# Two scans over all heads and half-width sums in VectorE's attention loop

## What was changed

The running maximum is taken by two scans over all four heads at once, one backwards along the edges and one forwards, over buffers that lie head by head with 16 places each, and over a `links` buffer that ScalarE fills for each group; eight min and max operations over growing distances and four scans of one head each go. Each of the 13 sums is done as two of half the columns. VectorE's waits on itself are for constant values of a semaphore that it clears at the end of each group, and `updated` rises by 2 in a group, from the last step alone, and not by 15.

```diff
-        self.group_updates = {GAT: self.steps + 1, PNA: 2 * self.steps}[kind]
+        self.group_updates = {GAT: 2, PNA: 2 * self.steps}[kind]
...
+        links_all = sb("links", [P, SLOTS * H * 16 + 1])
...
                     nc.scalar.copy(src_win[:, z, 0:p.steps], src_i[:, at]).then_inc(src_rdy, 1)
+                    if p.kind == GAT:
+                        nc.scalar.copy(links[:, z, :, 1:15], keep[:, 1, at].unsqueeze(1).broadcast_to([P, H, p.steps]))
                     nc.scalar.copy(keep_win[:, z, :, 0:p.steps], keep[:, :, at]).then_inc(keep_rdy, 1)
...
-                        act.wait_ge(small, rnd * (GAT_SMALL * SLOTS) + (p.small0 + GAT_SMALL * s + 16))
+                        act.wait_ge(logits_rdy, rnd * (GAT_LOGITS * SLOTS) + (p.logits0 + GAT_LOGITS * (s + 1)))
...
@@ -1422,62 +1412,59 @@
                     dve.wait_ge(keep_rdy, rnd * SLOTS + (p.groups0 + s + 1))
                     kw = keep_win[:, s, :, :]
                     if p.kind == GAT:
-                        s0 = p.small0 + GAT_SMALL * s
-                        sat = rnd * (GAT_SMALL * SLOTS)
-
                         def after(n):
-                            dve.wait_ge(small, sat + (s0 + n))
+                            dve.wait_ge(chained, n)
 
                         edges = bass.ds(rnd * (SLOTS * p.steps) + s * p.steps, p.steps)
 
-                        e = e_b[:, 0:p.steps, :]
-                        v.tensor_tensor(e, rows[:, :, GATW:GATW + H], ad_lane[:, edges, :], ALU.add).then_inc(small, 1)
+                        def flat(a):
+                            return a.rearrange("p h k -> p (h k)")
+
+                        def by_edge(a):
+                            return a.rearrange("p h k -> p k h")
+
+                        e, m = e_b[:, :, 1:15], m_b[:, :, 1:15]
+                        chain_of = links_all[:, 64 * s:64 * s + 65]
+                        v.tensor_tensor(by_edge(e), rows[:, :, GATW:GATW + H], ad_lane[:, edges, :], ALU.add).then_inc(chained, 1)
                         after(1)
-                        v.scalar_tensor_tensor(e, e, NEG_SLOPE, e, ALU.mult, ALU.max).then_inc(small, 1)
-
-                        frm = e_b
-                        for i in range(4):
-                            far = 2 ** i
-                            n = p.steps + 1 - far if i == 0 else p.steps - far
-                            linked = spans[i][:, bass.ds(rnd * (SLOTS * p.steps) + s * p.steps, n)]
-                            after(2 + 2 * i)
-                            v.tensor_tensor(far_b[:, 0:n, :], frm[:, far:far + n, :], over_heads(linked, H),
-                                            ALU.min).then_inc(small, 1)
-                            after(3 + 2 * i)
-                            v.tensor_tensor(top_b[:, 0:n, :], frm[:, 0:n, :], far_b[:, 0:n, :], ALU.max).then_inc(small, 1)
-                            frm = top_b
-                        after(10)
-
-                        for h in range(H):
-                            v.tensor_tensor_scan(m_b[:, 1:15, h], kw[:, 1, :], top_b[:, :, h], m_b[:, 0, h:h + 1],
-                                                 ALU.min, ALU.max).then_inc(small, 1)
-                        after(14)
-
-                        v.scalar_tensor_tensor(d_b[:, 0, :], m_b[:, 0, :], kw[:, 1, 0:1], m_b[:, 1, :],
-                                               ALU.min, ALU.subtract).then_inc(small, 1)
-                        v.tensor_tensor(d_b[:, 1:15, :], e, m_b[:, 1:15, :], ALU.subtract).then_inc(small, 1)
+                        v.scalar_tensor_tensor(e, e, NEG_SLOPE, e, ALU.mult, ALU.max).then_inc(chained, 1)
+                        after(2)
+
+
+                        v.tensor_tensor_scan(flat(top_b[:])[:, ::-1], chain_of[:, 1:65][:, ::-1], flat(e_b[:])[:, ::-1], 0.0,
+                                             ALU.min, ALU.max).then_inc(chained, 1)
+                        after(3)
+                        v.tensor_copy(top_b[:, :, 0], m_b[:, :, 14]).then_inc(chained, 1)
+                        after(4)
+                        v.tensor_tensor_scan(flat(m_b[:]), chain_of[:, 0:64], flat(top_b[:]), 0.0,
+                                             ALU.min, ALU.max).then_inc(chained, 1)
+                        after(5)
+
+                        v.scalar_tensor_tensor(d_b[:, :, 0], top_b[:, :, 0], kw[:, 1, 0:1], m_b[:, :, 1],
+                                               ALU.min, ALU.subtract).then_inc(logits_rdy, 1)
+                        v.tensor_tensor(d_b[:, :, 1:15], e, m, ALU.subtract).then_inc(logits_rdy, 1)
 
                     if type(rnd) is not int or rnd > 0 or s >= ROWS_SLOTS:
                         dve.wait_ge(rows_out[r], rnd * (SLOTS // ROWS_SLOTS * 16) + (p.rows0 + s // ROWS_SLOTS * 16))
                     if p.kind == GAT:
-                        v.tensor_copy(state[:, :, GATW:GATW + H], m_b[:, 1:15, :]).then_inc(small, 1)
-                        after(15)
-                        v.tensor_copy(m_b[:, 0, :], m_b[:, 14, :]).then_inc(small, 1)
+                        v.tensor_copy(state[:, :, GATW:GATW + H], by_edge(m)).then_inc(chained, 1)
                         dve.wait_ge(exp_rdy, rnd * SLOTS + (p.exps0 + s + 1))
                         for_heads = rows[:, :, 0:GATW].rearrange("p k (h c) -> p k h c", h=H)
-                        v.tensor_tensor(for_heads, for_heads, over_heads(cw_p[:, 1:15, :], HC), ALU.mult).then_inc(small, 1)
-                        after(GAT_SMALL)
+                        v.tensor_tensor(for_heads, for_heads, over_heads(by_edge(cw_p[:, :, 1:15]), HC), ALU.mult).then_inc(chained, 1)
                         dve.wait_ge(updated, at + n0)
                         v.tensor_tensor(state[:, 0, 0:GATW].rearrange("p (h c) -> p h c", h=H),
                                         prev[0][:, 0:GATW].rearrange("p (h c) -> p h c", h=H),
-                                        over_heads(cw_p[:, 0, :], HC), ALU.mult).then_inc(updated, 1)
-                        dve.wait_ge(updated, at + (n0 + 1))
+                                        over_heads(cw_p[:, :, 0], HC), ALU.mult).then_inc(chained, 1)
+                        after(8)
                         v.tensor_tensor(state[:, 0, 0:GATW], state[:, 0, 0:GATW], rows[:, 0, 0:GATW],
-                                        ALU.add).then_inc(updated, 1)
+                                        ALU.add).then_inc(chained, 1)
                         for k in range(1, p.steps):
-                            dve.wait_ge(updated, at + (n0 + k + 1))
-                            v.scalar_tensor_tensor(state[:, k, 0:GATW], prev[k][:, 0:GATW], kw[:, 0, k:k + 1],
-                                                   rows[:, k, 0:GATW], ALU.mult, ALU.add).then_inc(updated, 1)
+                            for z, f in enumerate((slice(0, GATW // 2), slice(GATW // 2, GATW))):
+                                after(9 if k == 1 else 9 + 2 * (k - 1) - 1 + z)
+                                v.scalar_tensor_tensor(state[:, k, f], prev[k][:, f], kw[:, 0, k:k + 1],
+                                                       rows[:, k, f], ALU.mult, ALU.add
+                                                       ).then_inc(chained if k < p.steps - 1 else updated, 1)
+                        dve.sem_clear(chained)
                     else:
                         dve.wait_ge(sq_rdy, rnd * (2 * SLOTS) + 2 * (s + 1))
                         for k in range(p.steps):
```

More of the change, by code:

```diff
@@ L27 @@
 BT = 5
-GAT_SMALL = 19
+GAT_LOGITS = 2
 ROWS_SLOTS = 2
@@ L66, in __init__ @@
         self.splits0 = b.splits0 + (5 if b.by_pe else 0) if b else 0
-        self.small0 = b.small0 + (GAT_SMALL * b.groups if b.kind == GAT else 0) if b else 0
+        self.logits0 = b.logits0 + (GAT_LOGITS * b.groups if b.kind == GAT else 0) if b else 0
         self.exps0 = b.exps0 + (b.groups if b.kind == GAT else 0) if b else 0
@@ L151, in build @@
         dst_i = sb("dst_i", [P, LANE], I32)
-        keep_all = sb("keep", [P, 2, LANE + 1])
-        keep = keep_all[:, :, 0:LANE]
+        keep = sb("keep", [P, 2, LANE])
         fresh = sb("fresh", [P, LANE], BF16)
@@ L189, in build @@
         eps = sb("eps", [P, 2])
[L190 to L195, removed]
+        e_b = sb("e_b", [P, H, 16])
+        top_b = sb("top_b", [P, H, 16])
+        m_b = sb("m_b", [P, H, 16])
+        d_b = sb("d_b", [P, H, 15])
+        links_all = sb("links", [P, SLOTS * H * 16 + 1])
         ad_first = sb("ad_first", [P, TW])
@@ L213, in build @@
         psC = [psY[0], psY[1], psL, psZ]
-        cw_p = psH[:, 0:15 * H].rearrange("p (k h) -> p k h", h=H)
+        cw_p = psH[:, 0:15 * H].rearrange("p (h k) -> p h k", h=H)
+        links = links_all[:, 0:SLOTS * H * 16].rearrange("p (s h k) -> p s h k", h=H, k=16)
         ring = big[:, 0:SIDE]
@@ L293, in build @@
         assert NT * (2 * TW + D) <= GMAX and NT * 4 * D + 8 * P + BT * D <= SIDE and NT * 4 * D <= ABUF
-        spans = [keep_all[:, 1, 1:LANE + 1], dst_i[:].bitcast(BF16)[:, 0:LANE],
```

(8 more changed lines are left out.)

## What the kernel has to compute

```python
def _gat_layer(h, src, dst, Ws, Wd, a_s, a_d, bias):     # H = 4 heads, C = 32
    xs = (h @ Ws).reshape(N, H, C)
    xd = (h @ Wd).reshape(N, H, C)
    alpha_s = jnp.sum(xs * a_s, axis=-1)
    alpha_d = jnp.sum(xd * a_d, axis=-1)
    e = alpha_s[src] + alpha_d[dst]
    e = jax.nn.leaky_relu(e, NEG_SLOPE)
    emax = jax.ops.segment_max(e, dst, num_segments=N)
    ex = jnp.exp(e - emax[dst])
    denom = jax.ops.segment_sum(ex, dst, num_segments=N)
    alpha = ex / (denom[dst] + EPS)
    msg = xs[src] * alpha[:, :, None]
    out = jax.ops.segment_sum(msg, dst, num_segments=N)
    return out.reshape(N, H * C) + bias
```

## Where the time went without the edit

| | |
|---|---|
| time, median of 3 | 5804.7 us (5797.49 to 5805.79) |
| profiled execution | 5795.45 us, span 5793.6 us |
| busy: DVE, POOL, ACT, PE | 3664.9, 3241.7, 2651.2, 2356.5 us |
| share of the chain that ended last: POOL, issue, DMA, PE, DVE, ACT | 34, 17, 10, 10, 9, 7% |
| DVE, the 13 sums of each attention group (L1479) | 2184 of them, busy 782.1 us |

### One profiled run, no edit

One profiled execution on the slowest core, in us unless ns is written; L12 is line 12 of the kernel. 1 busy time (PEld: TensorE's weight loads), 2 busy tenths in 40 slices (PEclk: granted clock), 3 DMA queues, 4 the chain that ended last, 5 costly groups with the idle time before them and its releaser, 6 DMA issues.

```text
span 5793.6 us, 73039 instructions
## 1 busy us (share of the span) xinstructions
PE 2356.5 (41%) x16765; PEld 1650.3 (28%) x16765; DVE 3664.9 (63%) x10668; ACT 2651.2 (46%) x7239; POOL 3241.7 (56%) x3166
## 2 busy tenths in 40 slices
PE   4555595444444344444434444443000000003799
PEld 1111244333333244333324333332000000001544
DVE  8999896666666566666666666666555555556311
ACT  5666403766666276666617666662111111110200
POOL 0000004777777577777757777773788787874000
PEclk8999987777777577777757777775555555556899
DMA  4333551444444244444424444442555555563275
GB/s 138 131 131 131 188 195 40 126 114 121 120 120 120 64 120 121 118 121 116 120 70 113 120 119 120 114 120 63 182 211 216 218 208 215 217 221 135 105 260 213
DMA packets 323034, 824.63 MB, mean 142 GB/s; under 512 B 87998, under 2 KB 234410, under 8 KB 307950
## 3 DMA queue, kind: packets, MB, share of 16 engines
q1 hardware_dynamic: 217214, 597.69, 27.5%
q0 software_dynamic: 102192, 221.85, 16.5%
q10 hardware_dynamic: 3392, 2.75, 0.2%
HBM read 360.65 MB, written 461.39 MB: 142 GB/s over the span
## 4 chain that ended last, share of the span: by engine, by line
POOL 34%; issue 17%; DMA 10%; PE 10%; DVE 9%; ACT 7%; DVEq 0%; POOLq 0%; ACTq 0%; SPq 0%
POOL big L595 33%; DMA big<-table,src_win 9%; PE psT L841 5%; ACT hT L728 5%; ACT big L754 1%; PE psY L1024 1%; PE psY L994 1%; PE psY L942 1%; DVE big L1486 1%; DVE lane_x L1265 1%; DMA big<-A_d 1%; DVE big L1490 1%; ACT hT L734 1%; DVE far_b L1444 1%; DVE top_b L1447 1%
## 5 line engine op out<-in xcount | busy, mean ns | idle before, releaser
L595 POOL DMA_INDIRECT big<-table,src_win x2968 | 3049.4, 1027 | 967.5 <-issue 862.2
L956 PE MATMUL psY<-big,hT 128*128 128x140 bf16 x12600 | 1221.4, 270 | 1551.5 <-ACT hT L734 1550.2
L956 PEld LDWEIGHTS psY<-big,hT 128*128 128x128 bf16 x12600 | 1066.1, 120 | 1707.1 <-ACT hT L734 1575.1
L728 ACT ACTIVATE hT<-src_bc,node_c 128x128 bf16<-128x128 f16 x4200 | 1292.6, 388 | 87.6 <-DMA src_bc<-pe_src_d 86.9
L1479 DVE SCALAR_TENSOR_TENSOR big<-big,keep_win 128x132 f32<-128x132 f32 x2184 | 782.1, 358 | 78.5
L1486 DVE SCALAR_TENSOR_TENSOR big<-big,keep_win 128x256 f32<-128x256 f32 x784 | 375.8, 479 | 559.9 <-ACT big L754 532.5
L568 POOL DMA_INDIRECT start_ad<-big,start_i x75 | 77.1, 1028 | 968.7 <-DVE big L1377 953.5
L734 ACT ACTIVATE hT<-hT 128x640 bf16<-128x640 bf16 x840 | 590.3, 722 | 0.0
L753 ACT ACTIVATE big<-big 128x896 f32<-128x896 f32 x112 | 106.3, 950 | 988.0 <-DMA big<-table,src_win 988.0
L982 PE MATMUL psL<-ident,big 128*128 128x128 f32 x4 | 1.1, 428 | 1191.2 <-DVE big L1490 1191.2
L1434 DVE TENSOR_TENSOR e_b<-big 128x56 f32<-128x56 f32 x168 | 37.2, 221 | 684.3 <-DMA big<-table,src_win 667.4
(11 more groups left out here) (299 smaller groups left out, 3537.0 us busy)
## 6 DMA issues: line engine op xcount, KB each, us to landing
rows<-big SPq DMA_DIRECT2D x112, 1792.0 KB
rows<-big SPq DMA_DIRECT2D x168, 952.0 KB
big<-A_d SPq DMA_DIRECT2D x18, 6400.0 KB, 19.8
A_d<-big SPq DMA_DIRECT2D x396, 200.0 KB, 1.9
big<-table,src_win POOLq DMA_INDIRECT x2968
src_bc<-pe_src_d SPq DMA_DIRECT2D x168, 32.0 KB
table<-big SPq DMA_DIRECT2D x15, 350.0 KB, 3.3
big<-A_d SPq DMA_DIRECT2D x3, 1600.0 KB, 7.3
```

Source lines behind the costliest of these rows:

```text
L595: pool.indirect_dma_start(out=rows[:, k, p.gather_at:p.gather_at + p.table_w], out_offset=None, in_=table, in_offset=bass.IndirectOffsetOn ...
L728: ins = nc.scalar.activation(is_src[:, t, P:P + n], src_bc[:, s % 2, 0:n], ACT.Square, bias=node_c[:, t:t + 1], scale=-1.0)
L956: ins = nc.tensor.matmul(psY[k][:, 0:p.table_w], is_src[:, t, k * P:(k + 1) * P], table_s[:, t, c, 0:p.table_w], start=(t == 0 and c == 0) ...
```

## Timing with the edit

The kernel needs nearly the same time, 0.23% more.

The kernel with the change took 5811.9 us (median of 41 runs) beside 5797.7 us (median of 42) without it: 1.0023 times the time before, 95% interval 1.0015 to 1.0032, some 13 us slower. Single executions of either kernel lie up to some 25 us from their median, and the profiled one with the change took 5794.5 us, so the profile has to be read stage by stage and not by its span.

What follows compares the result with a forecast made beforehand. The prediction took GpSimd's gathers to bound the attention loop, so only the last group of each of three passes counted: 3.8 us each, 11 us off 5804.7 us, giving 5794 us, with a range of 5780 to 5806 us.

Steps and rivals of the forecast that it cites:

- The loop is bound by GpSimd, at some 1.25 us a gather: Attention passes: 13 gathers of 0.956 us plus some 0.30 us issuing make 16.3 us a group; VectorE's work is 12.3 us.
- Nearly all of VectorE's saving turns into longer waiting for gathers: Attention loop: some 3.8 us less VectorE work per group, 640 us over 168 groups, nearly all becoming waiting for gathers.
- The logits need 2.2 us instead of 4.4: Each attention group, first addition to multiplication by the exponentials: about 2.2 us after dropping min/max operations and merging scans.
- The sums need 3.5 us instead of 5.08: Each attention group: 13 dependent sums of 0.39 us each, done in two interleaved halves of 66 columns, fall to 3.5 us.
- The estimate of 0.27: Row sums of an attention group: estimated 0.27 us each in two interleaved halves of 66 columns, against 0.39 us whole.
- 3.8 us come off the end of each pass, 11 us in all: Last group of each attention pass, VectorE alone between gather and stores: 3.8 us saved, three times, 11 us.
- ScalarE's extra copy stays off the path: Each attention group: one more ScalarE copy, about 0.2 us, issued behind the indices GpSimd waits for, so costing no time.
- The sum started from 5804.7 us: Whole kernel: forecast time taken as 5804.7 us before the change, less 11 us, giving 5794 us.
- The way to slower that was named: Attention passes: halves gain nothing, tails give 6 us, stores bunching against gathers cost 8 us; 5807 us; chance of slower 0.09.

## Review

### Why the prediction was wrong

The main cause of the measured outcome, 13 us slower (ratio 1.0023), is that the halved row sums hold up GpSimd's indirect gathers, which set the pace of the attention passes: the mean gather took 965 ns with the change and 956 ns without it. The halving alone, made in the kernel before, gave 965 ns and a ratio of 1.0036 (1.0021 to 1.0051); the change without the halving gave 959 ns and 0.9988 (0.9971 to 1.0004). The three attention passes got 19.5 us longer in the traces, and the summed time of their gathers grew by the same 19.5 us; 8.6 us came back between the passes.

- "The loop is bound by GpSimd, at some 1.25 us a gather": right. VectorE lost 184 us of busy time and the passes got no shorter; its idle time ahead of the logits (the first operations of a group) rose from 665 to 1025 us.
- "Nearly all of VectorE's saving turns into longer waiting for gathers": the step that failed. It took the gather's 0.956 us as GpSimd's own, a number that VectorE couldn't move. In fact most gathers take 0.944 us. Apart from a few long ones at the start of each pass, alike in all the kernels, the rest was the time for which a gather is held while VectorE reads two SBUF inputs. With the second input of the 26 half sums moved to PSUM, which leaves the gathered rows out of them, the gathers fell to 950 ns and the kernel to 0.9959 of the time before (0.9943 to 0.9974). The change raised the time that gathers beside sums were held from 12.8 to 30.6 us in the three passes. A half sum holds a gather for about as long as a whole one, some 0.13 us, and there are twice as many: 323 of 572 gathers begun beside half sums were lengthened, 141 of 570 beside whole ones. The trace had the sign of it before the change: gathers of 1.07 us among those of 0.94, 112 of 114 such while sums ran.
- "The logits need 2.2 us instead of 4.4": right, 2.04 instead of 4.38 in the loop. In the last group of a pass, the one that counts, they took 3.77 us before, so there the gain was 1.7 us.
- "The sums need 3.5 us instead of 5.08": wrong. Two halves of a step take 0.40 us, what the whole one took (0.39): each half starts 0.20 us after the one before. The estimate of 0.27 left out what a sum costs whatever its width. 0.06 us of that is the factor read for each partition, paid twice: with a fixed number in its place the 26 halves took 3.76 us, near the 3.5 forecast, against 4.27 for 13 whole sums.
- "3.8 us come off the end of each pass, 11 us in all": wrong in size. VectorE's part of the last group got 1.7 us shorter in each pass (11.6 to 9.9), not 3.8, by the two terms above: 5.0 us in all. Between the last gather of a pass and the first of the next, 2.1, 3.2 and 3.3 us went, 8.6 in all. Of the other 3.5 us, 2.4 are a shorter wait for the last gather (2.9 to 3.9 us from its start to the logits before, 2.6 after), whose cause stays open.
- "ScalarE's extra copy stays off the path": right. GpSimd's waits for the indices that ScalarE copies fell from 11.0 to 1.2 us between 1000 and 3900 us.
- The sum started from 5804.7 us, the median of three runs; that of 42 is 5797.7. The forecast was 11 us off the time and the result is 13 us on it, so on the better base the miss is some 24 us and not the 18 between 5794 and 5811.9.
- The way to slower that was named had halves that save nothing in the sums, tails that give only 6 us, and stores of finished rows that bunch against the gathers. The first came about, the tails gave 5.0 us of VectorE's work. The stores are not what made the kernel slower: with one input in PSUM they were the same in number and size, and the gathers short.

The Trainium skill, "SBUF — State Buffer", section "Who interferes with whom", has the rule: two SBUF inputs on VectorE contend with a GpSimd instruction that reads SBUF. The runs agree, by one gather of over 0.994 us in 769 with one input in PSUM against 340 in 762 with both in SBUF. The same page of the Trainium skill, in the section "SBUF: two separate sides", says that whichever of the two instructions starts first gets the shared pair of ports for the whole instruction and the other is blocked. The measured stretch is shorter: here a sum of 132 columns, recorded as 0.36 us, never held a gather for more than 0.14 us, the first 40 gathers of each pass left out.

What stays open: the change with whole sums still had 5.8 us more in the three passes than the kernel before, all of it in longer gathers and 5.1 us of it beside sums. That its logits end sooner, which shifts the sums against the gathers, would do it, but no run separates this from the copy of `links`, the waits or the clear. Whether the factor lengthens the time for which a half sum holds isn't shown either: with the fixed factor none held a gather for more than 0.07 us, but there gathers came at few offsets. Nor was it tried to have half sums with both inputs and the full factor at a pace chosen to stay clear of the gathers.

### What to carry to other kernels

Where GpSimd's gathers set the pace, an instruction of VectorE with two SBUF inputs isn't free because VectorE is idle half of the time: look whether the gathers beside it are longer than the shortest ones, and put one input in PSUM where that can be had (here it made the three passes 32 us shorter, in a test kernel that leaves the gathered rows out of the sums, so how to do it with the right values was not tried). Splitting an instruction into halves pays only if its width is most of its cost: here each half paid 0.06 us again for the factor. Measure the distance from start to start before, not the recorded duration. And a saving on an engine off the path is worth what it takes off the ends of the passes, which is to be read in the last group of a pass: in this kernel the logits of a group inside the loop took 4.38 us, those of the last one 3.77.

### What the runs showed of the hardware

- An indirect gather of 128 rows takes 0.944 us with a gap of 0.30 us behind it, and is held for up to 0.13 us by one two-input sum of 132 columns. In the PNA pass, which the change leaves alone, two-input operations of 256 columns follow each other every 0.40 us. In the trace after, 256 of the 425 gathers that overlap such an operation took over 0.994 us (mean of the 425: 1.42 us), and one of the other 359. A gather of 2.47 us among them:

```profile
4402.45 0.48 DVE L1473 SCALAR_TENSOR_TENSOR big<-big,keep_win 128x256 f32<-128x256 f32 x1
...
4402.84 0.48 DVE L1477 SCALAR_TENSOR_TENSOR big<-big,keep_win 128x256 f32<-128x256 f32 x1
...
4404.05 2.47 POOL L592 DMA_INDIRECT big<-table,src_win  x1 [0.30 <-issue]
```

- A factor from SBUF, one for each partition, costs a sum 0.06 us against a fixed number: 26 halves went from 5.24 to 3.76 us, 13 whole sums from 5.06 to 4.27 us. A half sum of 66 columns with the factor holds gathers for some 0.13 us out of 0.20, a whole one of 132 columns for 0.13 to 0.18 us out of 0.39.
- Gathers and sums can fall into step: at 0.14 us from sum to sum 14 of 542 gathers took over 0.994 us, at 0.33 us 374 of 636. A change of 0.06 us in the distance of the half sums, by the fixed factor, moved the mean gather from 965 to 950 ns.
